# Attention scores from masked copies of keys and queries, with the second score pass three half batches behind the first

## The diff under test

**Scores.** `k_own` and `q_own` now hold four masked copies each of keys and of queries, laid out so that the four heads of 32 partitions stand side by side: one product has 512 columns instead of four with 128. A half batch is two maxima products (`maxima_of`) and two transposed plus two bf16 products (`exponents_of`); `pick` is gone, the mask is put on the maxima instead (`shift_rows` is four ACT copies with a 0/1 scale), and `turn_shift` writes to bank 7. `step(u)` issues the maxima of half batch `u` and then the transposed scores of half batch `u - 3`. The copies of group 0 are made by DVE, those of groups 1 to 3 by POOL (`own_keys`, `own_queries`, four instructions each); the bias is added when ACT copies `q_cols` and `k_cols`.

**Fusion by tokens.** Eight 128-column products give the fusion with tokens on the partitions; `turn_fusion` and ACT's copy go. The bias is added to `x_rows` beforehand by POOL (`add_bias`, four instructions; a broadcast DMA brings the bias). The scaling of the front norm moves from DVE to ACT (`normal_rows`).

**Values and sums apart.** `weighted_values` becomes two halves, values (part 0) and sums (part 1), at different places of the loop; the values have two buffers, the second zeroed by POOL.

**Order.** The work behind a group is done one batch group later than before (`first_norm` in the last batch of the next group, routing of group `g - 2` in group `g`), the idle `keys` (L887) are gone, and the end of the attention is interleaved with the first expert tiles.

The core of the diff:

```diff
-            def score_step(n, h):
...
-                for j in range(4):
-                    for i in range(2):
-                        if more:
-                            rows, at = head_rows(h, i, t1)
-                            top = pe.matmul(max_banks[:, i, j, :], q_own[g1 % 2][rows, j, at], k_cols[g1 % 2][rows, at],
-                                            start=True, stop=True)
-                        rows, at = head_rows(1 - h, i, t)
-                        pe.matmul(exp_banks[:, i, j, :], k_cols[g % 2][rows, at], q_own[g % 2][rows, j, at],
-                                  start=True, stop=False)
-                    for i in range(2):
-                        rows, at = head_rows(1 - h, i, t)
-                        last = pe.matmul(exp_banks[:, i, j, :], pick[rows, j, :], mnegT[rows, n % 2, :],
-                                         start=False, stop=True)
...
+                wait(pe, "mx_r", HALVES * n + h)
+                for i in range(2):
+                    rows, at = head_rows(h, i, t)
+                    last = pe.matmul(scores[:, i, :], q_cols[rows, g % 2, at],
+                                     k_own[g % 2][rows, t, :, :].rearrange("p j c -> p (j c)"), start=True, stop=True)
+                last.then_inc(s["sc_p"], 1)
+
+            def exponents_of(n, h):
...
+                if h == 0:
+                    pe.wait_ge(s["mT_s"], n + 1)
+                wait(pe, "exp_r", HALVES * n + h)
+                for i in range(2):
+                    rows, at = head_rows(h, i, t)
+                    pe.matmul(scores[:, 2 + i, :], k_cols[rows, g % 2, at],
+                              q_own[g % 2][rows, t, :, :].rearrange("p j c -> p (j c)"), start=True, stop=False)
+                for i in range(2):
+                    rows, at = head_rows(h, i, t)
+                    last = pe.matmul(scores[:, 2 + i, :], ones_bf[rows, :],
+                                     mnegT[rows, n % 2, :, :].rearrange("p j c -> p (j c)"), start=False, stop=True)
+                last.then_inc(s["st_p"], 1)
+
+            def step(u):
+
+                if u < HALVES * NT:
+                    maxima_of(*divmod(u, HALVES))
+                if LAG <= u < HALVES * NT + LAG:
+                    exponents_of(*divmod(u - LAG, HALVES))
...
             for n in range(NT):
                 g, t = divmod(n, TPC)
-                score_step(n, 0)
+                step(2 * n)
                 if n == 0:
+                    to_cols(LAYERS - 1, STEPS - 1)
+                    values(0, bank[5])
...
+                if n >= 3:
+                    weighted(n - 3, 1)
+                if t == 0 and 1 <= g < NG - 1:
+                    fusion(g + 1)
...
+                step(2 * n + 1)
+                if n >= 2:
+                    weighted(n - 2, 0)
...
+                turn_shift(n)
```

POOL's part, and the new places of DVE's:

```diff
+            def add_bias(c):
+
+                pool.wait_ge(s["x_norm"], c + 1)
+                rows = x_rows[:, TPC * c:TPC * (c + 1), :]
+                pool.tensor_tensor(rows, rows, fb_bc[:, :].unsqueeze(1).to_broadcast([P, TPC, P]),
+                                   ALU.add).then_inc(s["xb_r"], 1)
...
             layer_norm(LAYERS - 1, PAIRS - 1)
 
+            for c in range(1, NG):
+                add_bias(c)
+            pool.memset(v_z[:, 1, :], 0.0).then_inc(s["vz_odd_z"], 1)
...
+                for j in range(4):
+                    last = pool.tensor_scalar(dst[g % 2][:, :, j, :], tiles(src[:, g % 2, :]), own[:, j:j + 1], 1.0,
+                                              ALU.mult, ALU.mult)
+                last.then_inc(s["own_r"], 1)
...
+            running_counts(2)
+            scatter_rows(2)
+            coefficients(6, 1)
...
+                maxima(n, 0)
+                if n >= 3:
+                    attended(ch, n - 3)
...
+                maxima(n, 1)
...
+                if i == -1:
+                    route(ch, NG - 2)
+                    attended(ch, NT - 1)
+                if i == 0:
+                    routed(NG - 2)
+                    first = first_norm(NG - 1, FIRST_NORM[NG - 1])
```

More of the change, by code:

```diff
@@ new lines, in _ @@
+                if t == 2 and g >= 2:
+                    ranks(g - 2)
+                if n == 3:
+                    keys(1)
+                    queries(1, bank[5])
+                if t == 3 and 1 <= g < NG - 1:
+                    queries(g + 1)
+                step(2 * n + 1)
+                if n >= 2:
+                    weighted(n - 2, 0)
+                if t == 0 and g >= 2:
+                    back_to_cols(g - 2)
+                if n == 2:
+                    turn_xn(1)
+                if t == 2 and 1 <= g < NG - 1:
+                    keys(g + 1)
@@ L916, in turn_tile @@
+                if t == 2 and g >= 1:
+                    project(g - 1)
+                if t == 3 and g < NG - 1:
+                    values(g + 1)
+                turn_shift(n)
             def turn_tile(i):
@@ new lines, in query_cols, with normal_rows @@
+                act.activation(q_cols[:, g % 2, :], src[:, :], ACT.Identity, bias=col(R_BQ)).then_inc(s["q_cols_r"], 1)
+            def normal_rows(g):
+                act.wait_ge(s["norm_co_r"], FRONT_NORM[g] + 1)
+                wait(act, "xnb_r", g)
+                wait(act, "xnT_p", g)
+                for i in range(TPC):
+                    last = act.activation(xn[:, i, :], x1[:, i, :], ACT.Identity, scale=norm_co[:, 0, 0, i:i + 1],
+                                          bias=norm_co[:, 0, 1, i:i + 1])
+                last.then_inc(s["xn_r"], 1)
@@ L1463, in _, with routed @@
             dve.wait_ge(s["consts"], 2 + 2 * NE + 3 + len(PHASES) + 2 * (len(PHASES) - 1))
+            def routed(b):
+                places(ch, b)
+                for phase in range(len(PHASES)):
+                    if b == PHASES[phase][0]:
+                        steering(ch, phase)
             for n in range(NT):
                 g, t = divmod(n, TPC)
-                if n + 1 < NT:
-                    maxima(n + 1, 0)
-                if n >= 1:
-                    attended(ch, n - 1)
@@ L1547, in _ @@
                     finished(ch, i - 2)
-                if i == -1:
-                    first = first_norm(NG - 1, norms)
                 if i == 1:
@@ L1554, in _ @@
                 if i == 3:
-                    places(ch, NG - 1)
-                    steering(ch, len(PHASES) - 1)
+                    routed(NG - 1)
 _P = "L0_ffn_"
```

460 lines of the change are left out of this document (218 added, 242 removed).

## The program it belongs to

```python
x = x + (concat([h_fwd, h_bwd], -1) @ fusion_W.T + fusion_b)      # h_fwd, h_bwd: 4 layers of minGRU of layernorm(x)
src = layernorm(x)
q, k, v = ((src @ W + b).reshape(B, T, 16, 8) for W, b in ((Wq, bq), (Wk, bk), (Wv, bv)))
probs = softmax(einsum('bqhd,bkhd->bhqk', q, k) * 8 ** -0.5)
attn = einsum('bhqk,bkhd->bqhd', probs, v).reshape(B, T, 128) @ Wo + bo
y = layer_norm(src + attn) * ln1_g + ln1_b
e = floor(y @ router_w + router_b) mod 4                           # one expert a token
y = layer_norm(y + relu(y @ W1[e] + b1[e]) @ W2[e] + b2[e]) * ln2_g + ln2_b
out = x + y
```

## Baseline

| what | us |
|---|---|
| median of 3 runs | 363.2 (363.07 to 365.33) |
| the profiled execution | 363.53 |
| its span in the trace | 361.7 |
| busy: PE, DVE, ACT, POOL | 277.0, 243.1, 176.1, 144.8 |
| chain that ended last, by engine | PE 44%, DVE 27%, POOL 12%, issue 9%, ACT 3%, DMA 2% |

### Its profile

How to read it: one execution, slowest core, us unless ns; L and a number is a source line. 1 busy time by engine, 2 the same in 40 slices (tenths; PEclk the granted TensorE clock), 3 DMA queues, 4 the chain that set the end, 5 groups by cost and what they waited for, 6 DMA issues and landing times.

```text
span 361.7 us, 9124 instructions
## 1 busy us (share of the span) xinstructions
PE 277.0 (77%) x3299; PEld 209.8 (58%) x3299; DVE 243.1 (67%) x677; ACT 176.1 (49%) x352; POOL 144.8 (40%) x333
## 2 busy tenths in 40 slices
PE   2665686786876826898689999998986997869970
PEld 1243454455554513576377757677865777768860
DVE  5997698888798594365257648768751465737781
ACT  2323988977998763244534624463331132314420
POOL 2126566556466360131024005703300421655665
PEclk9998889988998987699899989999997598869995
DMA  5899900000000000000000000100300352465410
GB/s 151 233 338 336 287 3 1 0 2 0 0 3 2 0 0 2 0 4 2 2 2 3 5 2 2 63 2 32 92 18 2 98 164 63 120 181 164 142 53 19
DMA packets 21875, 23.42 MB, mean 65 GB/s; under 512 B 1826, under 2 KB 18496, under 8 KB 21832
## 3 DMA queue, kind: packets, MB, share of 16 engines
q1 hardware_dynamic: 17720, 14.68, 13.8%
q10 hardware_dynamic: 2736, 4.98, 4.8%
q0 software_dynamic: 1376, 3.18, 2.5%
HBM read 10.74 MB, written 12.29 MB: 64 GB/s over the span
## 4 chain that ended last, share of the span: by engine, by line
PE 44%; DVE 27%; POOL 12%; issue 9%; ACT 3%; DMA 2%; DVEq 1%; POOLq 1%; ACTq 0%; SPq 0%
PE bank L802 9%; PE scores L775 7%; PE scores L772 6%; DVE mneg L1371 5%; POOL ln_tmp L456 5%; DVE pair_st L1251 5%; DVE early L1245 4%; PE scores L931 4%; PE bank L946 4%; PE bank L614 3%; PE bank L708 2%; DVE early L1263 1%; PE scores L640 1%; DVE early L346 1%; DVE st L278 1%
## 5 line engine op out<-in xcount | busy, mean ns | idle before, releaser
L1099 ACT ACTIVATE probs<-scores 128x1024 f32<-128x1024 f32 x32 | 32.8, 1025 | 67.0 <-PE scores L779 67.0
L1371 DVE TENSOR_REDUCE mneg<-scores 128x8 bf16<-128x1024 f32 x32 | 39.2, 1224 | 26.9 <-PE scores L772 23.6
L1245 DVE TENSOR_TENSOR_SCAN early<-a_both,bank 128x512 f32<-128x512 f32 x32 | 38.9, 1215 | 4.6 <-issue 4.3
L1379 DVE RECIPROCAL sums<-bank 128x128 f32<-128x128 f32 x16 | 15.3, 958 | 32.9 <-PE bank L802 32.8
L431 POOL TENSOR_SCALAR a_both<-early 128x508 f32<-128x508 f32 x32 | 19.5, 611 | 34.9 <-ACT early L1005 31.0
L779 PE MATMUL scores<-mnegT,pick 32*128 32x128 bf16 x256 | 30.4, 224 | 0.0
L653 PE MATMUL scores<-ident,early 128*128 128x128 f32 x64 | 16.8, 329 | 15.7 <-DVE early L1263 14.8
L1156 ACT ACTIVATE h_bwd<-bank,vec 128x128 f32<-128x128 f32 x19 | 8.7, 457 | 40.6 <-PE bank L614 36.5
L614 PE MATMUL bank<-ident,early 128*128 128x128 f32 x136 | 24.2, 308 | 3.9 <-DVE early L346 1.6
L456 POOL TENSOR_TENSOR ln_tmp<-ln_tmp,minus_half 128x8 f32<-128x8 f32 x16 | 26.4, 1648 | 1.3
L653 PEld LDWEIGHTS scores<-ident,early 128*128 128x128 f32 x64 | 10.4, 170 | 27.1 <-issue 27.1
(11 more groups left out here) (239 smaller groups left out, 766.9 us busy)
## 6 DMA issues: line engine op xcount, KB each, us to landing
sorted_rows<-blank SPq DMA_DIRECT2D x1, 8710.0 KB, 31.7
w_of<-in_L_ffn_W_dram ACTq DMA_DIRECT2D x19, 256.0 KB, 2.8
late<-sorted_rows SPq DMA_DIRECT2D x15, 130.0 KB, 2.8
x_rows<-in_x_dram SPq DMA_DIRECT2D x4, 256.0 KB, 3.1
w_s<-in_L_ffn_W_dram SPq DMA_DIRECT2D x4, 256.0 KB, 3.7
x_rows<-sorted_rows SPq DMA_DIRECT2D x4, 130.0 KB, 2.4
ctx_rows<-in_ctx_dram SPq DMA_DIRECT2D x1, 256.0 KB, 3.2
ctx_rows<-in_L_ffn_b_dram SPq DMA_DIRECT2D x1, 256.0 KB, 31.7
```

The costliest lines, as they stand in the source:

```text
L1099: act.activation(probs[:, n % 2, :, :].rearrange("p (i h j) q -> p h i j q", i=2, j=4)[:, 1 - h], exp_banks, ACT.Exp, scale=SCALE).then_in ...
L1245: dve.tensor_tensor_scan(out_s, a, b, 0.0, ALU.mult, ALU.add).then_inc(s["s_ready"], 1)
L1371: dve.tensor_reduce(mneg[:, n % 2, h::2, 0:4], max_banks, AX.X, ALU.max, negate=True).then_inc(s["mx_r"], 1)
```

## Timing with the edit

The kernel now needs 4.6% less time.

The changed kernel takes **346.73 us** in the median of four runs (345.49 to 349.96), the kernel before 363.81 beside it; the ratio is 0.954, with a 95% interval of 0.946 to 0.961 (ratios leave disturbed executions out, medians don't). Measured again beside the later experiments it was 346.16, ratio 0.943 (0.933 to 0.952). Forecast were 346 and a range of 337 to 360. The profiled execution took 345.49, its span is 343.8: 17.9 us less than the span before.

A forecast was written before the change was run, and what follows sets the result against it. PE was taken to bound the attention, through its work per batch and its idle time between maxima and transposed scores. From the profiled 363.53, -20.6 to attention's end and +3 in the last chain gave 345.9, forecast 346, range 337 to 360.

The forecast's parts named there:

- Score steps: Attention: a step's maxima pair and transposed pair overlap in different row groups, 1.35 us a step, 2.36 without overlap.
- the rival without overlap: Attention steps: the second pair starts only behind the first, 2.36 us a step, +23, 369 us; chance 0.10.
- PE's sum: Attention, first step to last sums: all of PE's own work at full clock adds up to 107.9 us.
- 12 of waits: Attention: PE's remaining waits, in the first two batches, at turn_xn(1) and in the drain; about none in the steady part.
- Low clock: Attention: windows of 6.8 and 3.4 us at half clock remain, costing half of 10.2, 5 us.
- The wait that goes: Attention: the transposes' 12.1 us of waits for DVE's maxima go, except in batches 0, 1 and 15.
- The start: Before attention: first step at 141.9 after DVE's key copies, plus 2.5 us for POOL's additions (bounds -1.3 and 5.9).
- The end: Last group's chain: last division to last norm coefficient takes 9.9 us, was 6.1; between 0 and 3.8 more, 3 taken.
- as now: Last phase: its ten tiles follow the last group's chain unchanged, with no gain or loss.
- The sum: Whole kernel: -20.6 to the end of attention and +3 for the last group's chain, -17.6 us in all.
- 1.27 in the rival: Attention, POOL becomes late: its copies take 1.27 us instead of 0.61 and the memset blocks DVE, 352 us; chance 0.10.
- the rival's 8: Attention, the clock stays low longer, 27.2 us as before: +8, 354 us; chance 0.10.

The follow-up runs named there:

- e1_same_rows: Changed kernel with the halves of the transposed scores swapped, so both pairs of a step use the same two row groups: 369.88 us, ratio 1.007 to the kernel before.
- e12_after_again: The changed kernel itself, unaltered, measured and profiled again beside the later experiments: 346.16 us, ratio 0.943 to the kernel before.
- e5_late_shift: Changed kernel with the transposes of the maxima issued one step later and ACT's order adapted: 364.39 us, ratio 0.990 to the kernel before.
- e11_combined_start: Three products for no result before group 0's front norm, added to the 338.26 us kernel combining later POOL additions, two such products and new tail order: 340.04 us.

## Looking back

### Why the prediction was right, point by point

**Score steps.** Forecast 1.35 with the two pairs beside each other, measured 1.29, of which the bf16 pair is 0.22 (forecast 0.26). "Everything hangs on products of different row groups passing each other": e1_same_rows shows it, with a step of 2.13 where the rival without overlap had 2.36. Its time, 369.9 in the median and 366 by its ratio, is near that rival's 369; but the profiled execution has some 6 us of low clock in it, which the rival didn't have.

**PE's sum.** 107.9 at full clock were forecast. PE was busy for 117.8 us, in which 17.1 us (252.6 to 266.3, and 150.2 to 153.6) ran at half: 109.3. Its other time, 10.3, stands against 13.3 (12 of waits and 1.3 for the last division). Low clock cost half of 17.1, 8.5, instead of 5. That is how 126.2 became 128.1. Against the kernel before, read the same way (129.6 busy, 26.3 of it at half clock), the 19.6 us are 7.1 of PE's work, 7.9 of its other time and 4.6 of low clock. The last part is in some measure luck: the experiments show how the clock of the last steps differs between executions.

**The wait that goes.** The transposes' waits went from 12.1 to 7.6: 4.0 of it are the waits of the first two batches and 1.7 the last one, where the prediction left them; the other six are 1.9 together. e5_late_shift shows that the lag also has to cover the four copies of ACT, which the prediction put at nothing with the lag as its cover. That cover is real and worth 16 to 17 us.

**The start.** The forecast put three stalls of 1.25 in the place of the one of 1.34, 2.4 more, and took 2.5. The three links are 3.0 longer and the old stall is gone, 1.7 more; the memset adds 0.7 in the scaling (forecast 0, bound 3.4). Together 2.4. The base, 141.9, was some 0.8 too high, as a copy of DVE takes 0.42 and not 0.6, four times. So the first products come at 143.5, forecast 144.4.
The Trainium skill, SBUF — State Buffer (SBUF: two separate sides), names both kinds of stall: an operation of DVE with two SBUF inputs waits for the shared ports only against one of GpSimd that reads SBUF, one in a two-port mode against any. The runs agree: the memset, which reads nothing, left links with two inputs at 0.16 and held L329, which has one, for 1.83. That L329 runs in a two-port mode no run shows by itself.

**The end.** The coefficients came 11.6 behind the last division and not 9.9: DVE's part of the second expert tile (274.01, behind 2.44 of idle time) stood ahead of `places`, which the working missed. The chain to the last ten tiles cost 3.4, forecast 3, and 2.1 in the kernel's other profile. The tiles themselves took 1.7 less, where the prediction had "as now" without a row for it. That isn't a difference between executions: all thirteen profiles of kernels with the changed expert loop have 39.3 to 40.0 there. From the products at 305.15 to those of the last tile at 329.08 it is 23.9 us, 24.0 in e12_after_again; the kernel before had 26.3 (321.33 to 347.64), with as much low clock. The diff has a candidate that the prediction doesn't price: ACT's part of a tile's relu now stands one tile earlier in its order. No run tests it.

**The sum.** -19.6 against -20.6 to the last division, +3.4 against +3, -1.7 against 0: -17.9 against -17.6. The total is closer than its parts, and that is luck: the low clock and the late coefficients are paid by DVE's copies and by the tiles, which the sum had wrong the other way.

**The other rivals.** POOL wasn't late: its copies took 0.69 us (0.61 forecast, 1.27 in the rival), and no wait of PE for them is in the list. The clock did stay low longer than allowed for, by 3.5 us of the rival's 8.

**Open:** what ends the last group's chain once the delayed scatters are back in place wasn't tried; nor were the fusion by tokens and the split of values and sums by themselves.

### What to carry to other kernels

Products that use a part of the array's rows should be paired with products in the other rows: the same work in the same rows took 2.13 instead of 1.29 us a step, as much as the whole change gained. A lag between stages is to be counted in every engine's order, not in one: a half batch less, with ACT's order left as it was, cost 79 us, about half of it, by the estimate above, low clock. Work of POOL on SBUF belongs where DVE waits for something else, and a chain's gain is only had when all that stands behind it in the orders of the other engines moves along.

### What was not expected of the hardware

The same layers ended between 129.6 and 133.1 us in twelve executions, and one kernel had 13.7 or 6.9 us of low clock in its last steps: differences of 1% between such kernels are read from stretches, not from one time. A memset on POOL stalls some of DVE's operations (1.83 instead of 0.17) and not others beside it. The stall goes the other way too: in e11_combined_start an addition of POOL, 1.26 elsewhere, took 1.46 where a copy of DVE had started before it.
